# A gated recurrent step on one core: u's low part awaited inside r, z's products before those of in, p behind u's low part

### What does this kernel compute?

```python
hidden = emb[items]                                   # 512 x 50 x 128
input_in = A[:, :, :50] @ (hidden @ w_in.T + b_in) + b_iah
input_out = A[:, :, 50:] @ (hidden @ w_out.T + b_out) + b_oah
gi = concat([input_in, input_out], 2) @ w_ih.T + b_ih  # i_r, i_i, i_n
gh = hidden @ w_hh.T + b_hh                            # h_r, h_i, h_n
r = sigmoid(i_r + h_r); z = sigmoid(i_i + h_i)
n = tanh(i_n + r * h_n)
out = n + z * (hidden - n)
```

### What does the change do?

In r the three products with h now come first, and the wait for `u_lo` stands in front of the sixth product, the first to read it; the first product waits for `u_hi` alone, and the wait for the end of the setup comes behind the gate. TensorE takes z before in. VectorE makes `u_lo` before p. ScalarE takes z's sigmoid before the tanh. One wait for free buffers follows the new last gate.

```diff
--- before.py
+++ after.py
@@ -333,7 +333,7 @@
 
                 act.wait_ge(agg_done, c + 1)
                 if not (number(c) and c < 2):
-                    act.wait_ge(z_done, c - 1)
+                    act.wait_ge(in_done, c - 1)
                 src = ps_uh[:, :, 0:2 * P2].rearrange("p b (d t) -> p b d t", d=2)
                 dst = u_hi[par][:, :, :].rearrange("p d (b t) -> p b d t", b=4)
                 act.activation(dst, src, ACT.Copy).then_inc(u_hi_made, 1)
@@ -363,15 +363,15 @@
                     copy_h(c + 1, 1 - par)
                     split_u(c + 1, 1 - par)
 
+                act.wait_ge(z_done, c + 1)
+                if not (number(c) and c < 2):
+                    act.wait_ge(e_made, c - 1)
+                act.activation(z_sb[par][:, :], ps_z[:, 0:CT], ACT.Sigmoid).then_inc(z_made, 1)
+
                 act.wait_ge(p_made, c + 1)
                 if not (number(c) and c < 2):
                     act.wait_ge(o_made, c - 1)
                 act.activation(n_sb[par][:, :], p_sb[par][:, :], ACT.Tanh).then_inc(n_made, 1)
-
-                act.wait_ge(z_done, c + 1)
-                if not (number(c) and c < 2):
-                    act.wait_ge(e_made, c - 1)
-                act.activation(z_sb[par][:, :], ps_z[:, 0:CT], ACT.Sigmoid).then_inc(z_made, 1)
 
 
             chunks(act, step)
@@ -543,11 +543,12 @@
                 if not (number(c) and c + 1 >= NCH):
                     split_h(c + 1, 1 - par)
 
+                if not (number(c) and c + 1 >= NCH):
+                    split_u(c + 1, 1 - par)
+
                 dve.wait_ge(in_done, c + 1)
                 dve.wait_ge(t_made, c + 1)
                 dve.tensor_tensor(p_sb[par][:, :], ps_in[:, 0:CT], t_sb[par][:, :], ALU.add).then_inc(p_made, 1)
-                if not (number(c) and c + 1 >= NCH):
-                    split_u(c + 1, 1 - par)
 
                 dve.wait_ge(n_made, c + 1)
                 dve.tensor_tensor(d_sb[par][:, :], hT[par][:, :], n_sb[par][:, :], ALU.subtract).then_inc(d_made, 1)
@@ -622,13 +623,17 @@
                                          start=True, stop=True)
                 last.then_inc(agg_done, 1)
 
-            def gate(psum, g, terms, first=True, ends=True):
+            def gate(psum, g, terms, first=True, ends=True, low_of=None):
+
+
 
                 at = slice(g * H, g * H + H)
                 products = []
                 for w, hi, lo in terms:
                     products += [(C_hi[:, w, at], hi), (C_lo[:, w, at], hi), (C_hi[:, w, at], lo)]
                 for n, (w, x) in enumerate(products):
+                    if low_of is not None and n == 5:
+                        pe.wait_ge(u_lo_made, low_of + 1)
                     last = pe.matmul(psum[:, 0:CT], w, x, start=first and n == 0, stop=ends and n == len(products) - 1,
                                      skip_group_check=True)
                 return last
@@ -658,12 +663,12 @@
                     pe.wait_ge(t_made, c)
                 gate(ps_hn, 2, of_h).then_inc(hn_done, 1)
 
+                if not (number(c) and c < 1):
+                    pe.wait_ge(r_made, c)
+                pe.wait_ge(u_hi_made, c + 1)
+                gate(ps_r, 0, of_h + of_u, ends=False, low_of=c)
                 if number(c) and c < 1:
                     pe.wait_ge(setup_done, 1)
-                pe.wait_ge(u_lo_made, c + 1)
-                if not (number(c) and c < 1):
-                    pe.wait_ge(r_made, c)
-                gate(ps_r, 0, of_u + of_h, ends=False)
                 pe.wait_ge(rs_placed, k + 1)
                 if not (number(c) and c < 1):
                     pe.wait_ge(z_made, c)
@@ -679,8 +684,8 @@
                 pe.wait_ge(r_in_rows_begun, c + 1)
                 add_rows(j, ps_r, 0, 1, False, True).then_inc(r_done, 1)
                 add_rows(j, ps_in, 2, 1, False, False)
+                gate(ps_z, 1, of_u + of_h, first=False).then_inc(z_done, 1)
                 gate(ps_in, 2, of_u, first=False).then_inc(in_done, 1)
-                gate(ps_z, 1, of_u + of_h, first=False).then_inc(z_done, 1)
 
             chunks(pe, step)
 
```

### What does the profiler show before the change?

The page is one execution under the profiler, slowest core; times in us unless marked ns, Lnnn a source line. Parts: engine busy times, 40 slices in busy tenths (PEclk is TensorE's granted clock), DMA queues, the critical chain, the costliest instruction groups (busy, mean ns, idle before and its releaser), DMA issues.

```text
span 472.5 us, 10588 instructions
## 1 busy us (share of the span) xinstructions
PE 453.6 (96%) x3159; PEld 405.4 (86%) x3159; DVE 378.8 (80%) x641; ACT 208.2 (44%) x424; POOL 261.7 (55%) x267
## 2 busy tenths in 40 slices
PE   4699999999999999999999999999999999999993
PEld 3488998899899889889989988998998899899882
DVE  6758888887988888898888889888888988888873
ACT  2243544454454455445435544543544454454341
POOL 5777765655555564665556556555655655654000
PEclk9999999999999999999999999999999999999998
DMA  5543565555455555545555544555554455555114
GB/s 102 79 80 54 90 90 90 85 83 84 67 86 87 89 83 83 79 71 87 85 89 82 84 80 69 91 86 86 84 82 75 73 92 87 85 83 83 20 18 69
DMA packets 218289, 37.49 MB, mean 79 GB/s; under 512 B 213538, under 2 KB 215204, under 8 KB 218276
## 3 DMA queue, kind: packets, MB, share of 16 engines
q1 hardware_dynamic: 206640, 23.26, 36.5%
q0 software_dynamic: 8192, 13.15, 13.4%
q10 hardware_dynamic: 3444, 0.93, 0.9%
HBM read 27.85 MB, written 13.11 MB: 87 GB/s over the span
## 4 chain that ended last, share of the span: by engine, by line
PE 86%; DVE 5%; ACT 3%; issue 3%; DMA 1%; ACTq 1%; DVEq 0%
PE ps_r L632 26%; PE ps_z L632 18%; PE ps_in L632 14%; PE ps_uh L621 13%; PE ps_hn L632 6%; PE ps_r L639 6%; DVE u_lo L517 3%; DVE p_sb L548 2%; PE ps_in L639 2%; ACT hT_hi L322 1%; ACT hT L330 1%; PE ps_z L639 1%; DMA w_hh_sb<-in_L_rec_w_hh_dram 1%; PE ps_in L601 0%; PE ps_r L644 0%
## 5 line engine op out<-in xcount | busy, mean ns | idle before, releaser
L277 POOL DMA_INDIRECT h_nat<-in_L_rec_emb_dram,idx_all x256 | 258.3, 1009 | 170.8 <-PE ps_uh L621 94.8
L360 ACT ACTIVATE r_sb<-ps_r 128x400 f32<-128x400 f32 x64 | 32.3, 505 | 212.9 <-PE ps_r L639 209.8
L541 DVE SCALAR_TENSOR_TENSOR t_sb<-ps_hn,bhn_sb,r_sb 128x400 f32<-128x400 f32 x64 | 40.6, 634 | 58.5 <-ACT r_sb L360 56.9
L621 PE MATMUL ps_uh<-AT,h_nat 64*128 64x150 f32 x1024 | 83.7, 288 | 0.0
L621 PEld LDWEIGHTS ps_uh<-AT,h_nat 64*128 64x128 f32 x1024 | 74.9, 185 | 0.5 <-DMA h_nat<-in_L_rec_emb_dram,idx_all 0.5
L517 DVE TENSOR_TENSOR u_lo<-ps_uh,u_hi 128x800 fp32r<-128x800 f32 x64 | 62.7, 980 | 0.1
L339 ACT ACTIVATE u_hi<-ps_uh 128x800 fp32r<-128x800 f32 x64 | 55.1, 861 | 0.0
L632 PE MATMUL ps_r<-u_hi,C_hi 128*128 128x400 f32 x128 | 51.2, 400 | 2.6 <-DVE v_rows L526 1.8
L632 PE MATMUL ps_in<-u_hi,C_hi 128*128 128x400 f32 x128 | 50.7, 396 | 0.0
L508 DVE TENSOR_TENSOR hT_lo<-hT,hT_hi 128x400 fp32r<-128x400 f32 x64 | 36.9, 576 | 16.1 <-ACT hT L330 16.1
L369 ACT ACTIVATE n_sb<-p_sb 128x400 f32<-128x400 f32 x64 | 34.5, 539 | 30.9 <-DVE p_sb L548 30.9
(11 more groups left out here) (98 smaller groups left out, 981.5 us busy)
## 6 DMA issues: line engine op xcount, KB each, us to landing
out_dram<-oT SPq DMA_DIRECT2D x126, 100.0 KB
A_sq<-in_r_A_dram SPq DMA_DIRECT2D x256, 39.1 KB
h_nat<-in_L_rec_emb_dram,idx_all POOLq DMA_INDIRECT x256, 3.3
w_ih_sb<-in_L_rec_w_ih_dram ACTq DMA_DIRECT2D x1, 384.0 KB, 3.6
out_dram<-oT ACTq DMA_DIRECT2D x2, 100.0 KB
w_hh_sb<-in_L_rec_w_hh_dram ACTq DMA_DIRECT2D x1, 192.0 KB, 4.4
items_sb<-in_r_items_dram SPq DMA_DIRECT2D x1, 100.0 KB, 2.6
w_in_sb<-in_L_rec_w_in_dram ACTq DMA_DIRECT2D x1, 64.0 KB, 3.3
```

The costliest lines, as they stand in the source:

```text
L277: pool.indirect_dma_start(out=h_nat[j][:, t, :], out_offset=None, in_=emb, in_offset=bass.IndirectOffsetOnAxis(ap=idx_all[:, at:at + 1], a ...
L360: act.activation(r_sb[par][:, :], ps_r[:, 0:CT], ACT.Sigmoid).then_inc(r_made, 1)
L541: dve.scalar_tensor_tensor(out=t_sb[par][:, :], in0=ps_hn[:, 0:CT], scalar=bhn_sb[:, 0:1], in1=r_sb[par][:, :], op0=ALU.add, op1=ALU.mult) ...
L621: last = pe.matmul(uh[:, g % 2], h_nat[j][rows, g, :], AT[j // 2][rows, :, at:at + 2, 0:PART], start=True, stop=True)
```

### What were the times without the change?

| what | value |
|---|---|
| median of 3 runs | 475.38 us |
| profiled execution, its own time | 474.27 us |
| span of its trace | 472.5 us |
| TensorE matmul busy | 453.6 us (96%) |
| VectorE busy | 378.8 us (80%) |
| ScalarE busy | 208.2 us (44%) |
| mean granted TensorE clock | 0.992 |
| share of TensorE in the chain that ended last | 86% |
| one step, from the first product of in at 240.85 us to that at 247.74 us | 6.89 us |

### What did the forecast say?

The prediction took TensorE to bound the loop. From 475.4 us it took 12.5 for the removed wait, added 6 for a new wait and took 0.5 for start and end: 468.4 us; predicted 468.2, range 462.5 to 473.0.

### Did it help?

Faster: a run takes 3.4% less time than it did.

The changed kernel takes 459.4 us, the median of 4 runs (458.43 to 460.79), against 475.35 us before: a ratio of 0.9663, 95% interval 0.9628 to 0.9698.

What follows compares the result with a forecast made beforehand.

Steps and rivals of the forecast that it cites:

- what bounds the loop: In the loop TensorE is the bound: 96% busy, 86% of the chain of waits, products 0.19 us apart.
- the wait that goes: In front of r, TensorE's weight load waits for u's low part 63 times, 0.32 us each; this should vanish.
- what the wait is worth: In front of r, wait and restart together cost about 0.2 us a step, 12 us in 64 steps.
- the new wait: Before hn, for h's low part, every second step: about 0.1 us plus a restart of 0.1, 6 us in all.
- The first half of the argument: On VectorE: in ends later, nothing hides the tanh, so d starts at about 245.1 us instead of 244.23.
- The second half: On VectorE what follows moves 0.9 us, 0.3 absorbed; h's low part ends at 250.5, hn wants it at 250.4.
- The slower outcome: Exposed tanh, 0.75 us a step, makes VectorE set the pace: two steps 13.95 us, about 481 us; slower 0.06.
- the tail: At the kernel's end, p, tanh and d follow the last gate, which loses about 1.2 us.
- the start: At the kernel's start, up to 1.7 us gained, as the setup's wait comes behind r.
- The sum: Whole kernel: 475.4 - 12.5 + 6 - 0.5 = 468.4 us.

### Why was the prediction wrong?

The main cause of the gain is the later reading of u's low part in r. With that alone, and all other orders as before, the kernel took 456.17 us (0.9613 of before, interval 0.9583 to 0.9643); the whole change took 459.4 us (0.9663, interval 0.9628 to 0.9698). In the profiled execution of r alone the span fell by 17.8 us (472.5 to 454.7), 1.2 of them ahead of the first gate product behind the row terms, where r no longer waits first for the setup, and 16.6 in the loop.

**Right: what bounds the loop, and the wait that goes.** The prediction named the wait for u's low part in front of r as TensorE's one repeated wait for another engine. The trace of before has 63 such waits of the weight load, 20.4 us; the trace after has none.

**Undersized: what the wait is worth.** The prediction took 0.2 us a step from one step, where the load waited 0.29 us. The next step waits 0.39 us, as TensorE's weight loads in the timeline before show:

```profile
244.37 0.19 PEld L632 LDWEIGHTS ps_r<-u_hi,C_hi 128*128 128x128 f32 x1 [0.29 <-DVE u_lo L517]
251.34 0.19 PEld L632 LDWEIGHTS ps_r<-u_hi,C_hi 128*128 128x128 f32 x1 [0.39 <-DVE u_lo L517]
```

With r alone changed a step went from 6.91 to 6.66 us (ten steps: 69.13 and 66.63 us). So 0.25 us a step or 16 us in 63, where the prediction's sum had 12.5 (its text 12).

**Wrong: the new wait.** The step that failed is that in every second step h's low part would come 0.1 us too late for hn and cost 6 us with a restart. It came in time: it ended at 243.02 us, hn's first product started at 243.18, and no product was late. Counted from the step's first gate product (233.63 us), it ended at 9.39 us where 9.65 was forecast, and hn started at 9.55 as forecast. The first half of the argument held: in ends later, the tanh is exposed (0.60 us in front of d in all 64 steps), and d starts 4.26 us behind the step's first product, forecast as 4.25. The second half failed. From d to h's low part in the next step it took 5.10 us before (244.23 to 249.33), and the prediction let 0.3 us of that absorb the delay. After it took 4.56 us (237.89 to 242.45), so 0.54 us were absorbed. The distances of before held two waits, which begin with these lines of VectorE's timeline before:

```profile
247.15 1.25 DVE L470 STREAM_TRANSPOSE AT<-A_sq 128x1024 f32<-128x1024 f32 x1 [0.22 <-DVE A_sq L461]
248.47 0.63 DVE L541 SCALAR_TENSOR_TENSOR t_sb<-ps_hn,bhn_sb,r_sb 128x400 f32<-128x400 f32 x1
```

h's low part, at 249.33 us, had waited 0.22 us for h. From t to it 0.86 us became 0.51, as h had been copied long before. From A's transpose to t 1.32 us became 1.17: t before shows no idle time, but r's sigmoid had ended only at 248.44 us, so t stood at its input and not at the engine's pace. The other 0.04 us lie between d and the transpose. The prediction counted the first with 0.3 us and overlooked the second when it gave VectorE no slack in this step, and a forecast of a wait of 0.1 us cannot bear that.

That VectorE is close to its limit was right all the same. The 0.16 us between h's low part and hn's first product are no slack: hn's weight load followed h's low part by 0.06 us and led its product by 0.10, where it otherwise leads by 0.18. One added operation that moved the transpose by 0.17 us brought 30 waits of hn, 7.2 us in all at the weight load, and a time of 463.39 us against 459.4. So the new wait stayed away by a few hundredths of a us. The slower outcome that the prediction named, VectorE setting the pace with 13.95 us for two steps, did not come: two steps took 13.38.

**Right: the tail.** From TensorE's end to the end of the last transpose of the output it was 2.86 us before (464.64 to 467.50 us in the chain of waits) and 4.03 us after (449.97 to 454.00), since p, tanh and d follow the last gate: 1.2 us lost, as forecast. With r alone changed it stays 2.86 us (446.88 to 449.74).

**Not as forecast in the profiled execution: the start.** The prediction gave it up to 1.7 us, as r no longer waits first for the setup. The first gate product behind the row terms of the first step starts at 26.57 us, 0.2 later than the 26.39 of before. With r alone changed it starts at 25.21, and with p put back ahead of u's low part at 23.80. The last section shows what differed.

**The sum.** The spans of the two profiled executions, 472.5 and 459.0 us, differ by 13.5 us, less than the medians (15.95), as the one after is the slowest of its four. Up to that first gate product the kernel loses 0.2 us; from there to the last sigmoid of r it goes from 435.2 to 420.3 us and gains 14.9; behind it, it loses 1.2. The prediction had a net gain of 6.5 us in the loop. The 6 us for a wait that didn't come and the 2.4 us more in the loop make the miss, and the start took 1.9 us of it back.

**The parts of the change.** Not all that was changed pays. All four executions with r alone changed (455.41 to 457.64 us) were faster than all four of the whole change (458.43 to 460.79). u's low part ahead of p, alone, gave 470.05 us, since it helps only the steps without A's transpose. z's products before those of in make that order necessary: with p put back ahead of u's low part the kernel took 481.2 us, 1.5% more than before, because VectorE then makes u's low part only when in is done. And they lengthen the end. The whole change's loop is also slower than with r alone, 6.69 us a step against 6.66; why is not shown.

### What carries over to other kernels?

Where an engine waits ahead of a chain of products for an operand that only a later one reads, put the others first and wait at the reader; here that was worth more alone than with three other reorderings. Before a delay on a second engine is turned into a new wait, take each of its distances from a place where the operation followed the last one at once: an operation that shows no idle time can still have started at its input's end. And ask when the weight load needs the operand, not the product. A predicted lateness of 0.1 us is within the error of such a sum, and both outcomes belong into the forecast.

### What did the hardware show that was not expected?

A wait of a weight load costs TensorE a different time from the one that the profile lists. In an unbroken stream products start 0.18 us apart, and a product's weight load starts together with the product in front. In front of r before, the load waits 0.29 us and then starts together with its own product, both at 244.37 us, and that product is recorded as 0.45 us long instead of 0.35:

```profile
244.37 0.45 PE L632 MATMUL ps_r<-u_hi,C_hi 128*128 128x400 f32 x1
```

The first product so starts 0.29 us behind the one in front (244.08), 0.11 late, and the second starts 0.28 behind the first (244.65), 0.21 late. That is more than the first product's delay and less than the 0.29 listed. In sum, the 20.4 us of listed waits were worth 16, and the 7.2 us that the added operation brought cost 4.0. A gap of 0.28 to 0.29 us between a first and a second product stands also where no wait is listed, behind the row terms (after, 233.63 and 233.92 us). The Trainium skill, TensorE: Matmul & The Clock Gate, section Step-by-step: what each phase is for, says that in a stream the draining of one product overlaps the filling of the next, and that an isolated product can't hide its drain. No run here shows whether that is the reason or the load that starts only with its product.

The start depends on the clock. These are stretches of the start, before and then after (stretch: length, busy us and instructions of PE, PEld, DVE, ACT, POOL, then the granted clock, the share of the DMA and GB/s):

```profile
13.00:16.00 3.00, 3.00 (x8) 1.07 (x7) 2.87 (x6) 0.75 (x3) 2.36 (x3) 1.00 0.50 77
16.00:19.00 3.00, 1.23 (x17) 1.03 (x17) 1.28 (x4) 2.54 (x5) 2.12 (x3) 1.00 0.53 80
19.00:22.00 3.00, 1.22 (x4) 0.89 (x5) 2.93 (x5) 0.00 (x0) 2.39 (x3) 0.92 0.50 76
```

```profile
13.00:16.00 3.00, 0.21 (x1) 0.00 (x0) 2.87 (x7) 1.03 (x2) 2.38 (x3) 0.90 0.63 67
16.00:19.00 3.00, 2.37 (x16) 2.01 (x16) 0.47 (x2) 0.51 (x2) 2.10 (x3) 0.50 0.56 83
19.00:22.00 3.00, 1.79 (x5) 1.81 (x6) 2.39 (x4) 1.12 (x2) 2.39 (x3) 0.50 0.58 78
```

In the execution after, TensorE did almost nothing from 13 to 16 us, as its first aggregation waited 2.9 us for the gathered rows; then it ran at 0.50 of full speed, the lower of its two levels (1.2 GHz), and the aggregation took 2.37 us where it took 1.29 before. That ate what the later wait for the setup could have given there. With p put back ahead of u's low part, where TensorE has the same order, the clock from 16 to 25 us was 0.84, 0.59 and 1.00 by stretches of 3 us where it was 0.50 after, and the first gate product behind the row terms came 2.8 us sooner. Of the four executions after, the two with a mean clock of 0.982 took 460.79 and 460.23 us, the two with 0.989 and 0.991 took 458.43 and 458.58. Whether the change has a part in it, no run here separates.
